# A recurrence of 1024 channels as three chains instead of two, beside a feed-forward network in half passes

**Profiler page.** One profiled execution on the slowest core, in us unless ns is written; L12 is line 12 of the kernel. 1 busy time (PEld: TensorE's weight loads), 2 busy tenths in 40 slices (PEclk: granted clock), 3 DMA queues, 4 the chain that ended last, 5 costly groups with the idle time before them and its releaser, 6 DMA issues.

```text
span 3382.0 us, 68469 instructions; the slowest of 8 cores (3363.7 to 3382.0 us)
## 1 busy us (share of the span) xinstructions
PE 2068.4 (61%) x10280; PEld 1128.5 (33%) x10280; DVE 2902.0 (86%) x21633; ACT 2367.1 (70%) x18953; POOL 55.9 (2%) x149
## 2 busy tenths in 40 slices
PE   5666744566655665656666666666666666666541
PEld 3434422333333333333333333333333333333210
DVE  8888888999999999998888888888888888888876
ACT  7888866666666676666777776666666666676665
POOL 0000000000000000000000000000000000000000
PEclk6676666777777778777778878887887788888765
DMA  5545423544444544444444454554555555545321
GB/s 184 169 157 169 131 82 93 142 138 140 131 135 121 148 131 138 130 146 120 124 129 153 135 156 137 145 145 140 152 145 135 157 141 147 145 130 150 107 79 35
DMA packets 282321, 455.96 MB, mean 135 GB/s; under 512 B 31632, under 2 KB 162960, under 8 KB 277782
## 3 DMA queue, kind: packets, MB, share of 16 engines
q1 hardware_dynamic: 280512, 449.46, 45.4%
q0 software_dynamic: 1216, 2.11, 0.4%
q10 hardware_dynamic: 150, 0.02, 0.0%
HBM read 394.83 MB, written 58.72 MB: 134 GB/s over the span
## 4 chain that ended last, share of the span: by engine, by line
DVE 68%; ACT 27%; issue 3%; PE 1%; DMA 1%; SPq 0%; DVEq 0%; ACTq 0%
DVE pk L748 41%; ACT pk L881 18%; DVE pk L768 5%; DVE pk L779 5%; DVE xnq L593 4%; ACT d L909 3%; DVE stq L581 2%; ACT stage L891 2%; ACT h_odd L925 1%; DVE pk L643 1%; DVE pk L663 1%; DVE zb L669 1%; DVE raw L650 1%; DVE qb L676 1%; DVE hsT L633 1%
## 5 line engine op out<-in xcount | busy, mean ns | idle before, releaser
L881 ACT ACTIVATE pk<-pk 128x4 f32<-128x4 f32 x16126 | 1870.9, 159 | 981.9 <-DVE pk L748 975.6
L748 DVE TENSOR_TENSOR_SCAN pk<-pk,d 128x8 f32<-128x8 f32 x16126 | 2050.1, 173 | 455.9 <-ACT pk L881 448.2
L1062 PE MATMUL pk<-xfT,w1r 128*128 128x256 bf16 x4096 | 695.0, 327 | 983.3 <-ACT h_odd L925 469.4
L1062 PEld LDWEIGHTS pk<-xfT,w1r 128*128 128x128 bf16 x4096 | 434.8, 113 | 1282.6 <-issue 1166.7
L1034 PE MATMUL pk<-xsT,wb_sb 128*128 128x256 bf16 x1984 | 332.7, 324 | 0.0
L1080 PE MATMUL pk<-w2r,h_odd 128*128 128x512 bf16 x1024 | 291.2, 424 | 7.0 <-DMA w2r<-s_d 7.0
L768 DVE TENSOR_TENSOR pk<-pk,al 128x128 f32<-128x128 f32 x1024 | 288.6, 282 | 0.0
L779 DVE TENSOR_TENSOR pk<-pk,b_sb 128x128 f32<-128x128 f32 x1024 | 288.5, 282 | 0.0
L1034 PEld LDWEIGHTS pk<-xsT,wb_sb 128*128 128x128 bf16 x1984 | 204.6, 114 | 87.5 <-issue 25.3
L909 ACT ACTIVATE d<-pk 128x86 f32<-128x86 f32 x744 | 230.8, 310 | 0.0
L968 PE MATMUL pk<-wc_sb,hsT 128*128 128x512 bf16 x496 | 171.8, 510 | 0.0
(11 more groups left out here) (85 smaller groups left out, 1398.4 us busy)
## 6 DMA issues: line engine op xcount, KB each, us to landing
w1r<-s_d SPq DMA_DIRECT2D x512, 256.0 KB, 3.4
w2r<-s_d SPq DMA_DIRECT2D x1024, 128.0 KB, 3.3
raw<-w SPq DMA_DIRECT2D x32, 1024.0 KB, 6.0
xq<-xp SPq DMA_DIRECT2D x32, 512.0 KB, 4.0
s_d<-stage SPq DMA_DIRECT2D x64, 256.0 KB, 4.8
xq<-xm SPq DMA_DIRECT2D x32, 512.0 KB, 3.8
q_d<-qb SPq DMA_DIRECT2D x64, 256.0 KB, 2.4
raw<-xm SPq DMA_DIRECT2D x32, 512.0 KB, 5.5
```

Of the source, the lines that this page charges most:

```text
L748: i = vector.tensor_tensor_scan(out=u_ps[bk][t % 8], data0=h_in, data1=d1s, initial=0.0, op0=ALU.mult, op1=ALU.add)
L881: i = scalar.activation(out=h_out, in_=u_rd[bk][t % 8], func=AF.Tanh)
L1062: i = tensor.matmul(out=f1_ps[g % 2], lhsT=w1r[g % 3][:, 128 * dc:128 * (dc + 1)], rhs=xfT[i_ % 2][:, 256 * dc:256 * (dc + 1)], start=(dc ...
```

**Starting point.**

| | before |
|---|---|
| time, median of 3 (lowest to highest) | 3378.76 us (3374.99 to 3379.07) |
| span of the profiled execution, slowest core | 3382.0 us |
| instructions | 68469 |
| VectorE busy | 2902.0 us (86%), 21633 instructions |
| ScalarE busy | 2367.1 us (70%), 18953 instructions |
| TensorE busy | 2068.4 us (61%), 10280 matmuls |
| moved by DMA | 455.96 MB, 45.4% of 16 engines |
| chain that ended last | VectorE 68%, ScalarE 27%, issue 3% |

**Task.**

```python
B, L, D, H = 4, 8192, 1024, 4096
xn = layernorm(x)                                # over D
Bx = xn @ W_B.T + b_B
for t in range(L):                               # the recurrence
    h = tanh(A * h + Bx[:, t])
    hs[:, t] = h
s = hs @ W_C.T + b_C
h1 = gelu(xn @ binarize(w1).T + b1)              # binarize: mean(|w|) of a row times sign(w)
g  = silu(h1 @ binarize(w2).T + b2)
out = x + s * g
```

**Change tried.** The 8 chunks of channels are split into three chains of 3, 3 and 2 chunks instead of two of 4, so that a step has three scans and three tanhs, each over fewer elements. In the second half of the run each chain writes h into a run of a PSUM bank, which is copied out when the chain changes to a spare bank; these runs are now up to 42 steps or more instead of 16 to 32, and a fourth bank takes part. That bank comes from the second layer of the network: it summed two row halves (s = 0, 1) in two banks with each w2 tile, in 32 passes of 16 G steps; it now sums one row half in one bank, in 64 passes of 8 G steps, and loads each w2 tile once for each. The tanh of its silu goes to an SBUF buffer. The ring d1 is laid out by chunk and kind with the steps side by side, where it was by step. From the fifth tile on a normalisation is done in 16 operations of 64 columns instead of 8 of 128. In the last output pass the bias matmuls move behind the warming ones.

```diff
-NPS = 2 * NI
+CHAINS = ((0, 3), (3, 3), (6, 2))
+NW = len(CHAINS)
+CHAIN_OF = [_w for _w, (_o, _n) in enumerate(CHAINS) for _ in range(_n)]
+NPS = 4 * NI
+W2N = 8
...
+SWAP = {0: 0, 8: 1, 16: 2, 44: 0, 52: 1, 60: 2, 86: 0, 94: 1, 102: 2}
...
-    if _t > R0 and (_t - R0) % 16 == 0:
-        _w = 1 if (_t - R0) % 32 == 16 else 0
+    if _t >= R0 + 44 and (_t - R0) % 128 in SWAP:
+        _w = SWAP[(_t - R0) % 128]
...
+def n_norm(n):
+    return 8 if n < 4 else 16
...
-    nm = place(DVE_FREE, st[8] + 5, 8)
-    ev = place(DVE_FREE, nm[7] + 12, 4)
+    nm = place(DVE_FREE, st[8] + 5, n_norm(n))
+    ev = place(DVE_FREE, nm[-1] + (12 if n < 4 else 9), 4)
...
-    return FS + 24 * G + 16 * G * h
+    return FS + 28 * G + 8 * G * h
...
-    return p_base(h) + 8 * (k // 2)
+    return p_base(h) + 4 * (k // 2)
...
-        d1r = d1.rearrange("p (t c k) -> p t c k", c=8, k=2)
+        d1r = d1.rearrange("p (c k t) -> p t c k", c=8, k=2)
+        d1s = d1.rearrange("p (j t) -> p t j", t=RING)
...
-        bank = [pk[0].ap(), pk[7].ap(), pk[6].ap()]
-        u_ps = [[bank[w][:, 8 * p:8 * (p + 1)] for p in range(8)] for w in range(3)]
+        bank = [pk[0].ap(), pk[7].ap(), pk[4].ap(), pk[6].ap()]
+        def u_ps(w, bk, p):
+            return bank[bk][:, 8 * p:8 * p + 2 * CHAINS[w][1]]
+
+        def h_ps(w, bk, p):
+            n2 = 2 * CHAINS[w][1]
+            return bank[bk][:, HB + n2 * p:HB + n2 * (p + 1)]
...
-        acc = [pk[3 + s].ap() for s in range(2)]
+        acc = pk[3].ap()
...
-                for w in range(2):
-                    d1s = d1[:, 16 * sl + 8 * w:16 * sl + 8 * w + 8]
+                for w, (c0, n) in enumerate(CHAINS):
...
+                    i = vector.tensor_tensor_scan(
+                        out=u_ps(w, bk, t % 8), data0=h_in, data1=d1s[:, sl, 2 * c0:2 * (c0 + n)],
+                        initial=0.0, op0=ALU.mult, op1=ALU.add)
                     if t > 0:
                         i._wait_ge(s_h[w], t)
                     i.then_inc(s_u[w], 1)
...
-                for w in range(2):
+                for w, (c0, n) in enumerate(CHAINS):
...
-                    i = scalar.activation(out=h_out, in_=u_rd[bk][t % 8], func=AF.Tanh)
+                    i = scalar.activation(out=h_out, in_=pairs(u_ps(w, bk, t % 8)), func=AF.Tanh)
                     i._wait_ge(s_u[w], t + 1)
                     i.then_inc(s_h[w], 1)
...
-                    i = scalar.activation(out=acc[s][:, cs], in_=zb[s][:, cs], func=AF.Tanh, scale=0.5)
+                    i = scalar.activation(out=thb[:, cs], in_=zb[h % 2][:, cs], func=AF.Tanh, scale=0.5)
...
-                        for s in range(2):
-                            if k == 0 and h >= 1:
-                                tensor.wait_ge(s_q, 4 * (2 * (h - 1) + s + 1))
-                            i = tensor.matmul(out=acc[s], lhsT=hbuf[i_ % 2][k][:, 128 * s:128 * (s + 1)],
-                                              rhs=w2r[n % 6], start=(k == 0), stop=(k == HC - 1))
+                        if k == 0 and h >= 1:
+                            tensor.wait_ge(s_z2, 4 * h)
+                        i = tensor.matmul(out=acc, lhsT=hbuf[i_ % 2][k][:, 128 * s:128 * (s + 1)],
+                                          rhs=w2r[n % W2N], start=(k == 0), stop=(k == HC - 1))
                         i.then_inc(s_f2, 1)
```

More of the change, by code:

```diff
@@ L60 @@
 R0 = HALF + 128
-SEG = [{}, {}]
+SWAP = {0: 0, 8: 1, 16: 2, 44: 0, 52: 1, 60: 2, 86: 0, 94: 1, 102: 2}
+SEG = [{} for _ in range(NW)]
 TAKE = []
-_left = 2
-_cur = [0, 1]
-_start = [R0, R0]
+_left = NW
+_cur = list(range(NW))
+_start = [R0] * NW
 for _t in range(R0, T):
-    if _t > R0 and (_t - R0) % 16 == 0:
-        _w = 1 if (_t - R0) % 32 == 16 else 0
+    if _t >= R0 + 44 and (_t - R0) % 128 in SWAP:
+        _w = SWAP[(_t - R0) % 128]
         TAKE.append((_w, _start[_w], _t - _start[_w], _cur[_w], 0, _t))
@@ L71 @@
         _start[_w] = _t
-    for _w in range(2):
+    for _w in range(NW):
         SEG[_w][_t] = (_cur[_w], _t - _start[_w])
-REST = [(_w, _start[_w], T - _start[_w], _cur[_w], 0, T) for _w in range(2)]
+REST = [(_w, _start[_w], T - _start[_w], _cur[_w], 0, T) for _w in range(NW)]
 _cuts = []
@@ L115, with c_nq @@
 LN_STEP = {}
+LN_LAST = {}
+def n_norm(n):
+    return 8 if n < 4 else 16
+def c_nq(n):
+    return 8 * min(n, 4) + 16 * max(n - 4, 0)
 def place_ln(n):
     st = place(DVE_FREE, LN_BASE[n], 9)
-    nm = place(DVE_FREE, st[8] + 5, 8)
-    ev = place(DVE_FREE, nm[7] + 12, 4)
-    for i, t in list(enumerate(st)) + list(enumerate(nm, 11)) + list(enumerate(ev, 23)):
+    nm = place(DVE_FREE, st[8] + 5, n_norm(n))
+    ev = place(DVE_FREE, nm[-1] + (12 if n < 4 else 9), 4)
+    LN_LAST[n] = nm[-1]
+    for i, t in list(enumerate(st)) + list(enumerate(nm, 11)) + list(enumerate(ev, 31)):
         LN_AT[t] = (n, i)
@@ L129 @@
     place_ln(_n)
-B0_STEP = LN_STEP[1, 26] + 2
+B0_STEP = LN_STEP[1, 34] + 2
 for _j in range(8):
@@ L146 @@
 FS += -FS % G
-assert LN_STEP[NPREP - 1, 26] < FS
+assert LN_STEP[NPREP - 1, 34] < FS
 def f1_step(g):
@@ L186 @@
     _t = place(DVE_FREE, _x[5], 1)[0]
-    assert _t < _x[5] + 16
+    assert _t < _x[5] + 8, (_t, _x)
     TAKE_AT[_t] = _x
@@ L199 @@
     for _f in range(2):
-        _s = HALF + 128 * (_j + 1) + (84 if _f else 22)
+        _s = HALF + 128 * (_j + 1) + (84 if _f else 26)
         WCM_STEP[_j, _f] = _s
@@ L206 @@
             OUT_STEP[_j, _n] = _s
-        assert _s < HALF + 128 * (_j + 1) + (124 if _f else 61), (_j, _f, _s - HALF - 128 * (_j + 1))
+        assert _s < HALF + 128 * (_j + 1) + (124 if _f else 68), (_j, _f, _s - HALF - 128 * (_j + 1))
 for _t, _x in TAKE_AT.items():
     assert (_x[1] - HALF) // 128 >= NJ - 1 or _t < WCM_STEP[(_x[1] - HALF) // 128, 0]
-EV = (("z1", 0), ("z2", 0), ("z1", 1), ("z2", 1), ("q", 0), ("q", 1))
+EV = ("z1", "z2", "q")
 EV_STEP = {}
@@ L215 @@
 for _h in range(NPS):
-    _s = p_base(_h) + 131
-    for _n in range(16):
+    _s = p_base(_h) + 67
+    for _n in range(8):
         EV_STEP[_h, _n] = _s = place(DVE_FREE, _s, 1)[0]
[L219 to L227, removed]
+    assert _s < p_base(_h) + 8 * G - 2
+    for _p, _t in enumerate(place(ACT_FREE, _s + 1, 4)):
+        TH_STEP[_h, _p] = _s = _t
+    for _n, _t in enumerate(place(DVE_FREE, _s + 2, 4)):
+        EV_STEP[_h, 8 + _n] = _t
+for _h in range(NPS - 1):
+    assert EV_STEP[_h, 11] < TH_STEP[_h + 1, 0]
 for _n in range(NPREP, NLN):
@@ L230 @@
 for _n in range(1, NLN - 1):
-    assert LN_STEP[_n, 26] < LN_STEP[_n + 1, 18] and LN_STEP[_n, 18] < LN_STEP[_n + 1, 8]
+    assert LN_STEP[_n, 34] < LN_LAST[_n + 1] and LN_LAST[_n] < LN_STEP[_n + 1, 8]
 for _b in range(1, NB // 2):
-    assert LN_STEP[LN_OF["s", 2 * _b + 1], 26] < bx_step(_b, 0) + 1
-CLR_STEP = place(DVE_FREE, LN_STEP[NLN - 1, 26] + 1, 1)[0]
+    assert LN_STEP[LN_OF["s", 2 * _b + 1], 34] < bx_step(_b, 0) + 1
+CLR_STEP = place(DVE_FREE, LN_STEP[NLN - 1, 34] + 1, 1)[0]
 assert CLR_STEP < R0
-LN_TR = {LN_STEP[_n, 18] + 1: _n for _n in range(1, NLN)}
-LN_LD = {LN_STEP[_n, 18] + 1: _n + 2 for _n in range(1, NLN - 2)}
-XM_ST = {LN_STEP[_n, 26] + 1: _n for _n in range(2, NLN) if LN_TILES[_n][0] == "m" and LN_TILES[_n][1] % 2 == 1}
+LN_TR = {LN_LAST[_n] + 1: _n for _n in range(1, NLN)}
+LN_LD = {LN_LAST[_n] + 1: _n + 2 for _n in range(1, NLN - 2)}
+XM_ST = {LN_STEP[_n, 34] + 1: _n for _n in range(2, NLN) if LN_TILES[_n][0] == "m" and LN_TILES[_n][1] % 2 == 1}
 WCM_AT = {t: x for x, t in WCM_STEP.items()}
@@ L252 @@
 W1_AT = {f1_step(g - 3) + 8: g for g in range(3, NI * HC)}
-W2_AT = {f2_step(n - 6) + 3: n for n in range(6, NPS * HC, 2)}
+W2_AT = {f2_step(n - W2N) + 3: n for n in range(W2N, NPS * HC, 2)}
 BX_AT = {bx_step(b, v): (b, v) for b in range(1, NB) for v in range(4)}
@@ L351, in build_nc @@
         w1r = [sb(f"w1r{p}", 1024, BF16) for p in range(3)]
-        w2r = [sb(f"w2r{p}", 512, BF16) for p in range(6)]
+        w2r = [sb(f"w2r{p}", 512, BF16) for p in range(W2N)]
         h_odd = sb("h_odd", HC * 256, BF16)
         zb = [sb(f"zb{p}", 512) for p in range(2)]
+        thb = sb("thb", 512)
         qb = [sb(f"qb{p}", 512) for p in range(2)]
@@ L376, in pairs, with h_run @@
             return ap.rearrange("p (c k) -> p c k", k=2)[:, :, 1]
-        bank = [pk[0].ap(), pk[7].ap(), pk[6].ap()]
-        u_ps = [[bank[w][:, 8 * p:8 * (p + 1)] for p in range(8)] for w in range(3)]
[L380 to L384, removed]
+        bank = [pk[0].ap(), pk[7].ap(), pk[4].ap(), pk[6].ap()]
+        HB = 64
+        def u_ps(w, bk, p):
[3 more added lines that the diff above has]
+            return bank[bk][:, HB + n2 * p:HB + n2 * (p + 1)]
+        def h_run(w, bk, p, cnt):
+            n = CHAINS[w][1]
+            run = bank[bk][:, HB + 2 * n * p:HB + 2 * n * (p + cnt)]
+            return run.rearrange("p (t c k) -> p c t k", c=n, k=2)[:, :, :, 1]
         f1_ps = [pk[1 + p].ap()[:, 0:256] for p in range(2)]
-        acc = [pk[3 + s].ap() for s in range(2)]
+        acc = pk[3].ap()
+        al2_ps = [pk[3].ap(), pk[2].ap()]
```

(103 more changed lines are left out.)

42 lines of the change are left out of this document (18 added, 24 removed).

**Effect.** Change in run time: +1.8%.

The changed kernel takes 3437.78 us (3437.22 to 3446.02), 1.0178 times the time before, 3378.91 us as the median of four executions (95% interval of the ratio 1.0164 to 1.0192): slower by 1.8%. The profiled execution's span is 3435.7 us, on core 6; the eight spans lie between 3414.1 and 3435.7 us.

The account below looks back on a forecast made before the run. The recurrence of 8192 steps was taken to bound the kernel: about 5180 steps at 0.430 us and 3010 at 0.405 make 3446 us, with 32 us around it 3478, lowered to 3455 us; range 3330 to 3540 us.

Parts of the forecast that it names:

- A step with a filler is bound by the latency of scan and tanh before, and by VectorE after: Recurrence steps: before, a filler step needs about 0.36 us of VectorE in 0.41; with a third scan 0.425 to 0.435 us.
- The size of that term: VectorE in filler steps: three scans 0.228 us, filler some 0.20 us; about 5180 steps at 0.430 us.
- The number of them: Fillers on VectorE: 5507 before, about 350 more after from doubled normalisations; about 5180 steps taken at 0.430 us.
- the forecast's sum: Whole kernel: filler steps at 0.42 us, if fillers drain earlier or scans shrink more with width, were said to give 3420 us.
- That the halved normalising pieces fit in 0.41 us: Normalising fillers on VectorE: halved and doubled in number, about 350 more fillers, fitting in a step of 0.41 us.
- Plain steps get shorter: Remaining recurrence steps, not bound by VectorE: 3010 of them at 0.405 us, against 0.41 us before.
- The 1024 further loads of w2 have idle queues: DMA loads of w2 for the second layer: 1024 more find idle queues; no time was added for them.
- ScalarE keeps room: ScalarE in each step: three tanhs take 0.22 us and a filler 0.19 us, so it has room.
- The rival, that three narrow scans fit beside a filler and all latencies fall to 0.400 us: VectorE scans: time mostly their elements, so three fit and the kernel takes 3310 us; chance of a faster kernel 0.24.
- fillers that drain earlier: Fillers on VectorE might drain a little earlier, bringing filler steps to 0.42 us; the forecast settled on 3455 us.

**Why the forecast of a slower kernel held, and which of its terms did not.**

The kernel became slower by 1.8% (3437.8 us after 3378.9), inside the forecast range of 3330 to 3540 us and near its 3455 us, but two of the terms behind that figure were wrong and one was missing. The loss has two causes of like size. Late w2 tiles cost 30 us: without any w2 load after the first eight the three-chain kernel was at 1.0090 times the time before instead of 1.0178, and the two-chain one at 1.0020 instead of 1.0110. The third scan beside fillers that leave it no room costs 23 to 24 us: going back to two chains alone took the ratio from 1.0178 to 1.0110, and without w2 reloads from 1.0090 to 1.0020. These are times of the slowest core, each good to about 7 us; by the mean step over all eight cores the third chain costs 3.7 to 4.0 ns a step, 30 to 32 us, and the late tiles 17 to 20 us. What is left, 0.2% or 7 us, was not taken apart; the two-chain kernel without these loads still stood still for 6.5 to 11 us by core (steps over 600 ns, less 430 ns each), the kernel before for 1 to 3 us.

Point by point:

- **A step with a filler is bound by the latency of scan and tanh before, and by VectorE after: right.** Before, nearly every step took 408 ns, with a filler or without (the 63 with an aggregate of statistics 434). After, a step with a 128-column filler is an unbroken row on VectorE: by the start times, scans follow each other after 76 and 71 ns, the filler starts 67 ns behind the third, and the next scan 195 ns behind the filler, together 409 ns.
- **The size of that term was wrong.** The forecast took 0.228 us for three scans and some 0.20 us for the filler, 0.425 to 0.435 us for some 5180 steps. The measured 0.214 and 0.195 us make 409 ns, which by chance is the old latency: these steps lost 2 ns each on average. Over 5180 steps this term was too large by about 0.02 us each, some 100 us. The number of them was too high as well: 5507 counts 258 scans of the start of the second half as fillers, 539 steps more than before carry one and not 350, and of all these 4690 carry a filler that is neither a normalising piece nor an aggregate. And with 0.42 us for a step with a filler the forecast's sum gives 3427 us, not 3420. The error was to read a scan's cost from the pair before (0.16 us): their first starts 90 ns ahead of the second and the filler 73 ns behind that, and the 90 is no measure of how close independent narrow scans can follow.
- **That the halved normalising pieces fit in 0.41 us was wrong.** Such a step takes 433 ns beside three scans and 408 beside two. With the later w2 loads left out of both, three chains against two on one core, the 984 such steps account for 984 x (434.7 - 409.5) ns = 25 us. The 63 aggregates add 3 us, the other fillers 9 us (2 ns each) and standstills 5 us, while shorter plain steps give 17 us back: 26 us in all on that core, the cost of the third chain. Halving them had gained nothing: a whole piece of 128 columns takes 0.46 to 0.47 us beside three scans in the first tiles of the changed kernel (its scans start at 27.93, 28.39 and 28.86 us), and two halves less a plain step are 2 x 433 - 401 = 465 ns.
- **Plain steps get shorter: right, and better than forecast.** 0.405 us was assumed, and they take 399 ns on average (408 before): narrower scans and tanhs shorten the chain of each, and give back some 20 us over 2454 steps.
- **"The 1024 further loads of w2 have idle queues" was wrong, and a missing term of 30 us.** The queues were 56.6% busy, so their average had room, but the ring had not. Before, six tiles at 4 steps each put 24 steps, 9.8 us, between two uses of a place in the ring; after, eight tiles at 2 steps each put 16 steps, 6.5 us. Landings took 3.3 us in the median before and 3.9 us after, 9.2 and 9.1 us at most. The long landings are not what cost most: of the 247 tiles that TensorE waited for, 20 took over 6.5 us, and their median was 4.3 us. Those tiles had only 3.6 us between the issue of the load and TensorE being ready, because TensorE used the eight tiles faster at times than the schedule has it. TensorE waited 9 us for tiles before and 234 us after; most of that was absorbed, but VectorE stood still for 42 us on the slowest core (3 us before, and 13 us without these loads). Halving the bytes of each load, with all loads kept, moved the ratio from 1.0178 to 1.0134; loading each tile only once, in bursts at the same pace, moved it to 1.0174, which is nothing.
- **ScalarE keeps room: right.** It was 79% busy, and waits of VectorE for it of over 150 ns come to 6 us. In plain steps VectorE still waits 88 ns for the tanh, which is the latency of the chain and no lack of room.
- **The rival, that three narrow scans fit beside a filler and all latencies fall to 0.400 us:** its first half came true for 128-column fillers, which is why the third scan cost 24 us and not over 100, though not because a scan's time is its elements (173 ns at 8, 163 ns at 4 to 6). Plain steps did come to 0.399 us. Steps with a filler gained nothing because VectorE's own 409 ns took the place of the latency.

So the total was near by luck: one term about 100 us and the plain steps some 15 us too large, against the missing late tiles (30 us), normalising pieces (25 us) and smaller terms. The sum itself, 3478 us, lay 40 us above the measured time; 23 us were taken off it for fillers that drain earlier, which is the way that term was wrong.

**To carry to other kernels.**

Splitting a chain of dependent small operations shortens each link only by its elements, while the engine pays the interval from one instruction to the next once more; add up those intervals for a step, fillers included, from start to start. When a change halves the reuse of a tile, compare the lead with the landings in the trace, and not the queues' average use with what is free. Take the lead from the trace too, from the issue of a load to its engine being ready: here the schedule had 6.5 us between two uses of a place, and the late tiles had 3.6 us. On engines that work in order, a single late tile of a side task can halt the main chain (2.09 us of ScalarE and 2.02 us of VectorE in the case shown).

**What the runs showed of the hardware that was not expected.**

- Independent scans of 4 to 6 columns on VectorE start 71 to 80 ns apart in steps with a filler although each lasts 157 to 173 ns, and a filler of 128 columns that lasts 286 ns holds the next scan up by 195 ns. The Trainium skill, page "Vector Engine (DVE) Microarchitecture Reference", section "Measured stream behaviour on trn2", gives built-in operations some 75 ns per instruction after queue overlap and 1.04 ns a column, from 1024 columns up, by an estimate 208 ns for 128 columns; the trace agrees within some 10 ns for the scans and is 13 ns shorter for the filler.
- Halving the columns of the normalising operation from 128 to 64 took its length only from 332 to 303 ns, longer than the 286 ns of a two-tensor operation of 128 columns.
- A scan of 8 elements read from a ring in which they lie 2 KB apart took 173 ns, as with neighbours; ScalarE's copy of 86 elements fell from 310 to 238 ns when they were written side by side instead of 64 bytes apart.
- Tiles of 128 KB landed in 3.9 us and tiles of 64 KB in 2.7 us (medians), and the quickest of either took 2.2 and 1.7 us. The Trainium skill, page "DMA: Bandwidth & Descriptors", section "Anatomy of one DMA — SWDGE (gpsimd) path", fits 2.0 us plus the bytes at 436 GB/s to transfers that GpSimd issues, by an estimate 2.3 us for 128 KB and 2.15 us for 64 KB; the quickest here, issued by SyncE, lie below that, the medians above.
